# Attention row maxima over 1024 keys: some of them from the relu of the difference of the key halves

### What does this kernel compute?

```python
xn = layernorm(x)
# attention: 16 heads of 16 features, 8 key heads, S = 1024, B = 2
q, k = compute_rope(q), compute_rope(k)
scores = jnp.einsum('bsdkg,btdk->bkgst', q, k) / jnp.sqrt(jnp.float32(E))
w = jax.nn.softmax(scores, axis=-1)
ctx = jnp.einsum('bkgst,btdk->bkgsd', w, v)
s = ctx @ W_O.T
# feed-forward: every weight is an entry of a table of 16
w = lut[idx]                                    # 688 x 256, three times
g = silu(down(silu(gate(xn)) * up(xn)))
x = x + s * g
# second block: time mix (a recurrence), and a mixture of 8 experts with 2 chosen per token
```

### What does the change do?

The maximum over 1024 keys is the maximum over 512 columns of b + relu(a - b), where a and b are the scores of the first and of the second half of the keys. The difference of the rotated key halves is built once for each batch (GpSimd subtracts, ScalarE and GpSimd cut it into a high and a low part, SyncE writes it to DRAM) and loaded for each group. For a changed unit TensorE multiplies the queries by the key difference into the first bank and by the second half of the keys into the second bank; ScalarE writes the relu of the first bank to SBUF, and VectorE adds the second bank to it and takes the maximum in one instruction. Changed are the first 26 units, which use four pairs of banks in turn, and of the later ones each with k % 4 == 3. There ScalarE runs the relu right behind the fourth exponential of the step. The placing of the maxima of group 0 goes from ScalarE's DMA queue to SyncE's. The table sums are held for all of the weights, where there were two pieces in turn, so that the high part is no longer awaited before a piece is begun. The core of the diff, in which LOWEST is the lowest float32:

```diff
+    def difference(pool, bb):
+
+        pool.wait_ge(rot_ready, 6 * bb + 6)
+        if bb >= 1:
+            pool.wait_ge(kd_out, 32 * bb)
+        nc.gpsimd.tensor_tensor(kd[:], krot[0][:], krot[1][:], ALU.subtract).then_inc(kd_ready, 1)
+
+    def difference_high(act, bb):
+        act.wait_ge(kd_ready, bb + 1)
+        if bb >= 1:
+            act.wait_ge(kd_out, 32 * bb)
+        nc.scalar.activation(kdh[:], kd[:], ACT.Copy).then_inc(kd_hi, 1)
+
+    def difference_low(pool, bb):
+        pool.wait_ge(kd_hi, bb + 1)
+        nc.gpsimd.tensor_tensor(kdl[:], kd[:], kdh[:], ALU.subtract).then_inc(kd_lo, 1)
+
+    def difference_out(sp, bb):
+        sp.wait_ge(kd_hi, bb + 1)
+        sp.wait_ge(kd_lo, bb + 1)
+        for i, src in ((HI, kdh), (LO, kdl)):
+            dst = m.kd_rows[:, K_AT[i], bb * BLK:(bb + 1) * BLK]
+            sp.dma_start(dst, src[:].bitcast(F32).unsqueeze(1).broadcast_to([P, dst.shape[1], BLK])).then_inc(kd_out, 16)
+
+    m.difference_out, m.difference_high = difference_out, difference_high
+
     def cut(act, tb):
...
-        for tb in range(NB):
-            low_parts(pool, tb)
+        for bb in range(B):
+            for tb in (2 * bb, 2 * bb + 1):
+                low_parts(pool, tb)
+            difference(pool, bb)
+            difference_low(pool, bb)
...
-    MX = [bank[0:2], bank[2:4]]
+    FIRST = NST + AHEAD
+
+    def pair(k):
+
+        return 2 * (k % 4) if k < FIRST else 2 * (k % 2)
+
+    def by_relu(k):
+
+        return k < FIRST or k % 4 == 3
+
+    def relu_number(k):
+        return k if k < FIRST else FIRST + (k - FIRST) // 4
+
+    def diff_tile(n):
+        return n if n < 2 else 2 + n % 2
+
+    def load_diff(sp, n):
+        bb, kv = divmod(n, KV)
+        q = diff_tile(n)
+        if n == 2:
+            sp.wait_ge(m.prod_k, 2 * NB)
+        if n >= 4:
+            sp.wait_ge(max_done, (n - 1) * NST)
+        for g in range(G) if n < 2 else (1,):
+            sp.dma_start(KD[q][g * HEAD_ROWS:g * HEAD_ROWS + NROW, :].bitcast(F32),
+                         m.kd_rows[kv * HD:(kv + 1) * HD, :, bb * BLK:(bb + 1) * BLK].rearrange("r s t -> (r s) t")
+                         ).then_inc(kd_in[q], 16)
...
         for i in range(2):
             sp.wait_ge(m.part_out[i], 16 * m.OUTS)
         sp.wait_ge(m.ones_ready, NQK)
+        m.difference_out(sp, 0)
         load_qk(sp, 0, (0,))
-        for n in range(1, NQK):
+        load_qk(sp, 1)
+        sp.wait_ge(m.kd_out, 32)
+        for n in range(2):
+            load_diff(sp, n)
+        for n in range(2, NQK):
             load_qk(sp, n)
-        for tb in range(NB // 2, NB):
-            m.block_out(sp, tb)
+        sp.dma_start(idx[:, 0:KC * GUW].rearrange("p (c n) -> p c n", c=KC),
+                     a["gu_idx"].rearrange("(c p) n -> p c n", p=P)).then_inc(idx_in, 16)
+        m.block_out(sp, NB // 2)
+        load_diff(sp, 2)
+        place_max(sp, 0)
+        m.block_out(sp, NB // 2 + 1)
+        m.difference_out(sp, 1)
         for i in range(2):
             sp.wait_ge(m.part_out[i], 16 * m.OUTS * NB // 2)
+        sp.wait_ge(m.kd_out, 64)
         sp.dma_start(lut[:], a["lut"].rearrange("(o s) -> o s", o=1).broadcast_to([P, LUT])).then_inc(lut_in, 16)
-        sp.dma_start(idx[:, 0:KC * GUW].rearrange("p (c n) -> p c n", c=KC),
-                     a["gu_idx"].rearrange("(c p) n -> p c n", p=P)).then_inc(idx_in, 16)
...
-        nc.gpsimd.tensor_tensor(wsum[:, c % 2, :], wsum[:, c % 2, :], wtmp[:, slot % 2, :],
-                                ALU.add).then_inc(lut_add, 1)
+        w = wsum[:, c * PIECE:(c + 1) * PIECE]
+        nc.gpsimd.tensor_tensor(w, w, wtmp[:, slot % 2, :], ALU.add).then_inc(lut_add, 1)
...
+    def part_above(act, k):
+
+        act.wait_ge(max_ps, k + 1)
+        if k == 0:
+
+            act.wait_ge(m.prod_k, 2 * NB)
+        nc.scalar.activation(relus[k % 4 if k < FIRST else 0][:], bank[pair(k)], ACT.Relu).then_inc(relu_done, 1)
 
     def attend_scalar(act):
         m.project_scalar(act)
-        place_max(act, 0)
+        part_above(act, 0)
+        part_above(act, 1)
+        m.cut(act, NB - 1)
+        for k in range(2, FIRST):
+            part_above(act, k)
+            if k == 12:
+                m.difference_high(act, 1)
         for n in range(NG):
...
                 nc.scalar.activation(pt[:, k % NPT, :], ring(k)[:], ACT.Exp,
                                      scale=float(E) ** -0.5).then_inc(p_ready, 1)
+                unit = (n + 1) * NST + AHEAD + G * (i // NJ) + 1
+                if i % NJ == NJ - 1 and unit < NG * NST and by_relu(unit):
+                    part_above(act, unit)
...
             col = i % G * NTT + i // G
-            nc.vector.tensor_reduce(mx[:, n % 2, col:col + 1], m.psum[:, 2 * (k % 2):2 * (k % 2) + 2, :],
-                                    AX_XY, ALU.max).then_inc(max_done, 1)
+            out, j = mx[:, n % 2, col:col + 1], pair(k)
+            if by_relu(k):
+
+                dve.wait_ge(relu_done, relu_number(k) + 1)
+                above = relus[k % 4 if k < FIRST else 0]
+                nc.vector.tensor_tensor_reduce(above[:], bank[j + 1], above[:], 1.0, LOWEST, ALU.add, ALU.max,
+                                               out).then_inc(max_done, 1)
+            else:
+                nc.vector.tensor_reduce(out, m.psum[:, j:j + 2, :], AX_XY, ALU.max).then_inc(max_done, 1)
...
             n, i = divmod(k, NST)
             if i == 0 and h == 0:
                 pe.wait_ge(qk_in[n % NQK], 16 * m.LOADS * (n // NQK + 1))
-            if k >= 2 and h == 0:
-                pe.wait_ge(max_done, k - 1)
+            back = 4 if k < FIRST else 2
+            if k >= back and h == 0:
+                pe.wait_ge(max_done, k - back + 1)
             if k == 1 and h == 0:
 
                 pe.wait_ge(m.v_out, NT)
+            if k == 2 and h == 0:
+
+                pe.wait_ge(m.prod_q, 4 * NB)
+                pe.wait_ge(m.prod_k, 2 * NB)
             st, g = divmod(i, G)
-            mm = nc.tensor.matmul(MX[k % 2][h][:], QS[n % NQK][rows(g, NROW), st * P:(st + 1) * P],
-                                  KS[n % NQK][rows(g, NROW), h * BLK:(h + 1) * BLK], start=True, stop=True)
+            keys = KS[n % NQK][rows(g, NROW), h * BLK:(h + 1) * BLK]
+            if by_relu(k) and h == 0:
+                q = diff_tile(n)
+                pe.wait_ge(kd_in[q], 32 if n < 2 else 16 * (n // 2))
+                keys = KD[q][rows(g, NROW), :]
+            mm = nc.tensor.matmul(bank[pair(k) + h], QS[n % NQK][rows(g, NROW), st * P:(st + 1) * P], keys,
+                                  start=True, stop=True)
             if h == 1:
                 mm.then_inc(max_ps, 1)
```

More of the change, by code:

```diff
@@ L112, in program @@
         m.k_rows = nc.dram_tensor("k_rows", (KV * HD, len(K_SLOTS), T), F32, kind="Internal").ap()
+        m.kd_rows = nc.dram_tensor("kd_rows", (KV * HD, len(K_SLOTS), B * BLK), F32, kind="Internal").ap()
         m.m_rows = nc.dram_tensor("m_rows", (B * KV, NPART, G * S), F32, kind="Internal").ap()
@@ L146, in qkv_stage @@
     prod = at("rope_prod", [P, 6, BLK], F32, b); b += 6 * BLK * 4
-    rot = at("rotated", [P, 3, BLK], F32, b); b += 3 * BLK * 4
+    m.rot_at = b
+    rot = at("rotated", [P, 2, BLK], F32, b); b += 3 * BLK * 4
     st = at("bn_st", [P, NT, 6], F32, b); b += NT * 6 * 4
@@ L165, in qkv_stage @@
         local(n) for n in ("prod_q", "prod_k", "rot_ready", "part_hi", "part_lo"))
+    kd_ready, kd_hi, kd_lo = local("kd_ready"), local("kd_hi"), local("kd_lo")
+    m.kd_out = kd_out = local("kd_out")
     ones_ready = m.ones_ready = sem("ones_ready")
@@ L174, in qkv_stage @@
     m.KS = [at(f"KS{i}", [P, S], F32R, m.qk_at + (NQK + i) * S * 4) for i in range(NQK)]
-    part_at = m.qk_at - 2 * 3 * NPART * BLK * 4
+    part_at = m.part_at = m.qk_at - 2 * 3 * NPART * BLK * 4
     assert b <= part_at, b
     part = at("part", [P, 2, 3, NPART, BLK], F32R, part_at)
+    krot = [at("k_rotated0", [P, BLK], F32, m.rot_at + 2 * BLK * 4), at("k_rotated1", [P, BLK], F32, m.p0)]
+    kd = at("k_diff", [P, BLK], F32, m.p0 + BLK * 4)
+    kdl = at("k_diff_l", [P, BLK], F32R, m.p0 + BLK * 4)
+    kdh = at("k_diff_h", [P, BLK], F32R, m.qkv_end)
+    assert 2 * BLK * 4 <= KC * NQ * 4
     LOADS = m.LOADS = 2 * G
@@ L220, in block_out, with rotated @@
                 sp.dma_start(dst, src).then_inc(part_out[tb % 2], 16)
+    def rotated(tb, u):
+        return rot[:, u, :] if u < 2 else krot[tb % 2][:]
+    def difference(pool, bb):
[18 more added lines that the diff above has]
+    m.difference_out, m.difference_high = difference_out, difference_high
     def cut(act, tb):
@@ L228, in cut @@
                 act.wait_ge(part_out[tb % 2], 16 * OUTS * (tb // 2))
-            nc.scalar.activation(part[:, tb % 2, u, 0, :], rot[:, u, :], ACT.Copy).then_inc(part_hi, 1)
+            nc.scalar.activation(part[:, tb % 2, u, 0, :], rotated(tb, u), ACT.Copy).then_inc(part_hi, 1)
     def take_v(act, tb):
@@ L241, in low_parts @@
```

(69 more changed lines are left out.)

### What does the profiler show before the change?

The page is one execution under the profiler, slowest core; times in us unless marked ns, Lnnn a source line. Parts: engine busy times, 40 slices in busy tenths (PEclk is TensorE's granted clock), DMA queues, the critical chain, the costliest instruction groups (busy, mean ns, idle before and its releaser), DMA issues. The chain is left out here.

```text
span 864.7 us, 17911 instructions
## 1 busy us (share of the span) xinstructions
PE 780.4 (90%) x6593; PEld 503.9 (58%) x6593; DVE 694.2 (80%) x1094; ACT 524.5 (61%) x965; POOL 363.9 (42%) x296
## 2 busy tenths in 40 slices
PE   3999999999999999998999999899575989999996
PEld 2863333333333333332368888798465887999875
DVE  5789999999999999996137666567899877666586
ACT  4520688888788888886864333543757653666442
POOL 6430255535753575359410001003698680444340
PEclk9985799999999999997999999999587989999999
DMA  6497022222222222200029000000104423344352
GB/s 240 174 225 290 2 46 54 52 52 52 52 53 52 52 52 52 56 16 13 20 85 250 2 1 0 14 1 13 60 5 150 174 93 60 117 131 127 115 160 74
DMA packets 59510, 69.97 MB, mean 81 GB/s; under 512 B 24768, under 2 KB 46400, under 8 KB 59040
## 3 DMA queue, kind: packets, MB, share of 16 engines
q1 hardware_dynamic: 55272, 58.30, 24.9%
q0 software_dynamic: 3408, 9.38, 3.1%
q10 hardware_dynamic: 744, 1.15, 0.4%
HBM read 40.07 MB, written 26.62 MB: 77 GB/s over the span
## 5 line engine op out<-in xcount | busy, mean ns | idle before, releaser
L681 ACT ACTIVATE probs_t<-psum 128x512 f32<-128x512 f32 x512 | 271.6, 601 | 98.7 <-PE psum L781 96.7
L695 DVE TENSOR_REDUCE row_max<-psum 128x1 f32<-128x1024 f32 x256 | 297.7, 1213 | 6.2 <-PE psum L765 5.9
L622 POOL TENSOR_TENSOR lut_sum<-lut_sum,lut_tmp 128x1080 f32<-128x1080 f32 x60 | 151.8, 2530 | 160.6 <-DVE lut_tmp L720 159.9
L765 PE MATMUL psum<-KS,QS 48*128 48x512 f32 x512 | 188.7, 470 | 19.6 <-DVE row_max L695 18.6
L781 PE MATMUL psum<-QS,KS 50*128 50x512 f32 x512 | 194.7, 471 | 1.0 <-ACT probs_t L681 1.0
L781 PEld LDWEIGHTS psum<-QS,KS 50*128 50x128 f32 x512 | 82.9, 189 | 135.3 <-ACT probs_t L681 124.7
L793 PE MATMUL psum<-probs_t,VS 128*32 128x512 f32 x1024 | 139.1, 616 | 1.0
L765 PEld LDWEIGHTS psum<-KS,QS 48*128 48x128 f32 x512 | 81.3, 199 | 76.1 <-DVE row_max L695 70.9
L2420 POOL DMA_INDIRECT y_rows<-y_slot,ids x39 | 37.5, 961 | 62.4 <-ACT y_slot L2483 62.1
L720 DVE TENSOR_SCALAR lut_tmp<-lut_idx,lut 128x1080 f32<-128x1080 int32 x60 | 48.7, 813 | 10.2 <-POOL lut_sum L622 10.2
L1179 POOL TENSOR_TENSOR rstd<-var_eps,minus_half 128x4 f32<-128x4 f32 x8 | 8.4, 1044 | 100.5 <-DVE var_eps L1174 100.5
(11 more groups left out here) (322 smaller groups left out, 1801.9 us busy)
## 6 DMA issues: line engine op xcount, KB each, us to landing
KS<-k_rows SPq DMA_DIRECT2D x31, 192.0 KB, 4.6
QS<-q_rows SPq DMA_DIRECT2D x31, 192.0 KB, 4.9
x_rows<-zero_rows SPq DMA_DIRECT2D x1, 4992.0 KB, 17.8
x_slot<-x_rows SPq DMA_DIRECT2D x39, 128.0 KB, 2.2
m_raw<-experts_w SPq DMA_DIRECT2D x2, 2432.0 KB, 13.3
q_rows<-part SPq DMA_DIRECT2D x8, 512.0 KB, 8.7
y_token<-y_rows SPq DMA_DIRECT2D x8, 512.0 KB, 7.6
x_tok<-x SPq DMA_DIRECT2D x4, 512.0 KB, 7.4
```

What stands on the lines that cost most here:

```text
L622: nc.gpsimd.tensor_tensor(wsum[:, c % 2, :], wsum[:, c % 2, :], wtmp[:, slot % 2, :], ALU.add).then_inc(lut_add, 1)
L681: nc.scalar.activation(pt[:, k % NPT, :], ring(k)[:], ACT.Exp, scale=float(E) ** -0.5).then_inc(p_ready, 1)
L695: nc.vector.tensor_reduce(mx[:, n % 2, col:col + 1], m.psum[:, 2 * (k % 2):2 * (k % 2) + 2, :], AX_XY, ALU.max).then_inc(max_done, 1)
L765: mm = nc.tensor.matmul(MX[k % 2][h][:], QS[n % NQK][rows(g, NROW), st * P:(st + 1) * P], KS[n % NQK][rows(g, NROW), h * BLK:(h + 1) * BLK ...
```

### What were the times without the change?

| what | us |
|---|---|
| median of 3 runs | 882.0 (881.53 to 887.18) |
| span of the profiled execution | 864.7 |
| PE busy in it | 780.4 (90%) |
| DVE busy | 694.2 (80%) |
| ACT busy | 524.5 (61%) |
| POOL busy | 363.9 (42%) |
| row maxima, L695, 256 on DVE | 297.7 |
| exponentials, L681, 512 on ACT | 271.6 |
| products for the maxima, L765, 512 on PE | 188.7 |
| score products, L781, 512 on PE | 194.7 |

### Faster or slower?

The kernel now needs 3.5% more time.

The changed kernel takes 911.9 us (median of 4 runs, 910.9 to 914.1) against 881.8 us before (median of 4 runs): a ratio of 1.0349 (95% interval 1.0318 to 1.0381), which is 30 us slower.

The account below looks back on a forecast made before the run. The prediction took a loop through ScalarE's relu, VectorE's maxima and TensorE, about 5.7 us per four maxima, to bound the steady attention. It summed 882 + 26 - 8 = 900 us and predicted 898, 8 times in 10 between 866 and 914.

Parts of the forecast that it names:

- The step that VectorE's lighter maximum is not won: Steady attention: VectorE's saving of 29 us is not won; a loop through ScalarE of about 5.7 us sets the round.
- The step that 58 rounds lose 0.45 us each: Steady attention: the loop exceeds the earlier 5.2 us for four maxima and a lookup, costing +26 us over 58 units.
- The step that the first 26 maxima win 15 us and only about half of that is given back: Front: 26 maxima fall from 33 to 18 us; key-difference transfers and placing of maxima give back about half: -8 us.
- The strongest way to the other side: Steady attention: relu ready before VectorE's lookup ends, VectorE stays limit, 29 and 8 us won: 845 us; faster by over 1%: 0.25.

### Why was the prediction right on the steady part and wrong on the front?

The main cause: in the steady part, behind the first 26 maxima, the relu of each fourth maximum was put on ScalarE behind two exponentials whose scores are multiplied together with its own product. VectorE's maximum therefore waits for ScalarE, the next maximum waits for VectorE, and TensorE, in its order, holds the next scores back behind that maximum. This closes a loop of 5.87 us for a round of four maxima, where VectorE, full before, had taken 5.38 (the middle round of either trace). With the relu moved ahead of one of the two exponentials and nothing else changed, the kernel took 888.6 us where the changed one took 911.9; with the steady relu taken out and all the rest of the change kept it took 884.0. The steady relu is thus worth about 28 us of the 30.

- The step that VectorE's lighter maximum is not won, as a loop through ScalarE takes over: right. VectorE's time on maxima fell from 297.7 to 256.3 us, and 70.6 us of waiting for the relu came in, 58.4 of them behind the first 26 maxima. The loop was forecast as 5.7 us and measured 5.87. The hand-overs had been given less than 0.1 us in all; but from the start of the relu to the start of VectorE's sum it took 0.75 us, where 0.53 was counted, and from the start of the next full maximum to TensorE's next product 1.27, where 1.17 was counted.
- The step that 58 rounds lose 0.45 us each, +26 us in the steady part: right in sign, and near in size partly by luck. The old round was put at 5.2 us, from a short one; the middle one took 5.38. So both rounds were put about 0.2 us too low, and the two errors cancelled: the middle rounds differ by 0.49 us. (The forecast's own 5.7 less 5.2 gives 0.5 a round, which would have been 29 us.) In all the steady part is 31.8 us longer, 6 more than forecast. Some of that lies in single long rounds, as one of 8.13 us at a granted clock of 0.50, right behind the wait for the table of 16 values that is told next; the rest is not traced to a cause.
- The step that the first 26 maxima win 15 us and only about half of that is given back, -8 us in the front (these maxima and the start behind them): wrong, in sign too. The win held, 32.6 us falling to 19.2 where 18 was forecast. What failed is the half: 16.6 us were given back. The first maximum starts 7.5 us later, with TensorE 6.8 us without work for the key difference that goes through DRAM, and that is about all that the half allowed for. The term that was missing is a wait of VectorE behind the first 26 maxima, 9.1 us, for the table of 16 values, whose load SyncE issues behind a wait for the writes of the second batch's differences. In all the front is 3.2 us longer. With the table loaded earlier the kernel took 904.6 us, 7 less, and the fifth maximum behind the first 26 ended at 89.30 us, where it ended at 95.67 before the change: 6.4 us won, close to the 8.
- The strongest way to the other side, 845 us if the relu is ready when the lookup is through: it was not. VectorE stood idle for 0.94 us between the lookup and the sum. Even with one exponential less ahead of the relu it waited 0.59 us, and the middle round of 5.38 us was no shorter than before the change.
- The total of 898 us was 14 below the measured 911.9. By the traces 6 come from the steady part, 11 from the front and 2 from setting the forecast below its own sum of 900. 4 came back behind the last maxima, where the granted clock fell before the change and stayed at 1.00 after it; the forecast did not have them, and to that extent its nearness is luck. That makes 15, within the spread of the runs.

ScalarE's order decides here. The relu's products were multiplied at 254.63 to about 255.4 in a round whose relu started at 256.13, right behind the exponential. This agrees with the Trainium skill, page "TensorE: Matmul & The Clock Gate", section "Architectural detail: the array is 16× 32×32, not 1× 128×128", which says that ScalarE and VectorE take their queues strictly first in, first out.

VectorE was the fullest engine, 49.81 of 50 us, and relief of it made the kernel slower: it was then busy 43.42 of 50. The Trainium skill, page "Perfetto Trace Analysis", section "Identifying the Most-Contended Engine", says to optimize the engine of the highest occupancy first. The measurement differs here, as the work went to an engine that the first one then had to wait for.

### What carries over to other kernels?

Before a part of a full engine's work goes to another engine, write down the loop that the new hand-over closes: every wait and every instruction queued ahead, back to the same buffer. Its sum, and not the busy times, gives the new round; here it gave 5.7 us, and 5.87 was measured, where busy times promised under 5. Where such a piece is queued counts as much as what it costs: one place on ScalarE was 23 us. And a small load that an engine waits for should not be issued behind a wait for writes: here that cost VectorE 9.1 us and the kernel about 7.

### What did the runs show of the hardware that was not expected?

- The sum and maximum of two operands in one VectorE instruction is two records: 0.69 us for 512 columns with one operand in PSUM, and a read of the accumulator of 0.08 us that overlaps the next. From start to start it took 0.62 us, a little over half of the 1.14 us of a maximum over 1024 columns, from start to start (252.83 - 251.69 us in the trace after the change).
- TensorE's granted clock was 0.50 (1.2 GHz) from 60 us on in both traces. Before the change it rose within 95 to 100 us (0.80 in that window, then 1.00). After the change TensorE did nothing in 90 to 95 us, during the wait for the table, and the clock stood at 0.50 until 105 us and reached 1.00 (2.4 GHz) in 110 to 115 us.
